# Weights loaded straight to the place of their low parts, and bias rows brought in by TensorE

**Trace summary.** How to read it: one execution, slowest core, us unless ns; L and a number is a source line. 1 busy time by engine, 2 the same in 40 slices (tenths; PEclk the granted TensorE clock), 3 DMA queues, 4 the chain that set the end, 5 groups by cost and what they waited for, 6 DMA issues and landing times.

```text
span 197.4 us, 4692 instructions; the slowest of 8 cores (192.5 to 197.4 us)
## 1 busy us (share of the span) xinstructions
PE 170.9 (87%) x1824; PEld 134.3 (68%) x1824; DVE 136.5 (69%) x395; ACT 88.8 (45%) x192; POOL 73.1 (37%) x103
## 2 busy tenths in 40 slices
PE   6989658999999986979997989899848959999993
PEld 3667436689999973738843744477726825999992
DVE  5259782777396889797779976925879983575511
ACT  5035663394455441614942545384242116635450
POOL 6038700451043680362891253094055050151130
PEclk9999995899999998587999999999999965899999
DMA  4898999830000030133000000000000000000101
GB/s 139 238 294 169 198 220 311 262 88 21 5 0 0 3 108 2 24 139 105 1 3 0 3 2 3 0 3 0 3 0 3 0 0 7 0 3 0 53 0 53
DMA packets 7733, 12.16 MB, mean 62 GB/s; under 512 B 1440, under 2 KB 2976, under 8 KB 7712
## 3 DMA queue, kind: packets, MB, share of 16 engines
q1 hardware_dynamic: 7712, 11.87, 21.3%
HBM read 11.34 MB, written 0.52 MB: 60 GB/s over the span
## 4 chain that ended last, share of the span: by engine, by line
PE 59%; DVE 16%; DMA 10%; ACT 4%; issue 4%; SPq 3%; POOL 2%; POOLq 0%
PE bank L822 51%; DVE masked L1368 8%; DMA stage<-in_wo 4%; DMA ctx_cv<-in_cv 3%; SPq L594 3%; DMA stage<-in_w 3%; PE bank L942 3%; PE bank L902 2%; ACT probs L1129 2%; PE bank L976 1%; DVE tops L1355 1%; PE bank L1039 1%; ACT cprobs L1119 1%; DVE stream L1412 1%; DVE heads_out L1405 1%
## 5 line engine op out<-in xcount | busy, mean ns | idle before, releaser
L1368 DVE CUSTOM_DVE_ANT_0 masked<-bank,mask 128x128 f32<-128x128 f32 (+3 forms) x64 | 27.7, 484 | 3.9 <-PE bank L822 3.9
L1129 ACT ACTIVATE probs<-bank 128x384 f32<-128x384 f32 (+1 forms) x48 | 21.8, 539 | 8.8 <-PE bank L822 8.7
L1153 ACT ACTIVATE gelu<-bank,cols 128x256 f32<-128x256 f32 x32 | 15.2, 477 | 23.2 <-PE bank L822 23.2
L1544 POOL TENSOR_TENSOR hid_lo<-gelu,hid_hi 128x256 fp32r<-128x256 f32 x12 | 9.0, 751 | 39.2 <-DVE hid_hi L1419 21.6
L1101 ACT ACTIVATE turned_hi<-bank 128x256 fp32r<-128x256 f32 x28 | 10.4, 388 | 21.3 <-PE bank L902 21.0
L822 PE MATMUL bank<-turned_hi,up_w_hi 128*128 128x256 f32 x64 | 19.2, 300 | 0.0
L822 PE MATMUL bank<-down_w_hi,hid_hi 128*128 128x256 f32 x64 | 18.4, 287 | 0.0
L822 PE MATMUL bank<-turned_hi,up_w_lo 128*128 128x256 f32 x64 | 18.3, 286 | 0.0
L822 PE MATMUL bank<-turned_lo,up_w_hi 128*128 128x256 f32 x64 | 18.3, 286 | 0.0
L822 PE MATMUL bank<-down_w_hi,hid_lo 128*128 128x256 f32 x64 | 18.1, 282 | 0.0
L822 PE MATMUL bank<-down_w_lo,hid_hi 128*128 128x256 f32 x64 | 17.9, 280 | 0.0
(11 more groups left out here) (150 smaller groups left out, 452.7 us busy)
## 6 DMA issues: line engine op xcount, KB each, us to landing
stage<-in_w SPq DMA_DIRECT2D x16, 256.0 KB, 3.6
rows_bc<-in_rows SPq DMA_DIRECT2D x1, 896.0 KB, 8.4
norm_rows<-in_norm SPq DMA_DIRECT2D x3, 256.0 KB, 6.8
stage<-in_x SPq DMA_DIRECT2D x2, 256.0 KB, 4.7
stage<-in_wq SPq DMA_DIRECT2D x2, 256.0 KB, 4.9
ctx_ck<-in_ck SPq DMA_DIRECT2D x2, 256.0 KB, 5.5
ctx_rows<-in_ctx_rows SPq DMA_DIRECT2D x2, 256.0 KB, 6.7
ctx_cv<-in_cv SPq DMA_DIRECT2D x2, 256.0 KB, 6.8
```

The source lines that it names most:

```text
L1129: last = nc.scalar.activation(probs[unit("probs", step)][:, 0:width], banks_of(("score", h, g, b))[j][:, 0:width], ACT.Exp, scale=SCALE)
L1153: last = nc.scalar.activation(into[:], src[:, 0:TH], ACT.Gelu_apprx_tanh, bias=col("b11" if l else "b10", c))
L1368: last = nc.vector.tensor_tensor_reduce(masked[:, n % 2, 0:n_keys], banks_of(("peak", h, g, i))[j][:, 0:n_keys], mask[:, 512 - n_keys:], 1 ...
L1544: last = nc.gpsimd.tensor_tensor(hid[u][1][:], gelu[u][:], hid[u][0][:].bitcast(F32), ALU.subtract)
```

**Old kernel.**

| what | value |
|---|---|
| median of 3 runs | 199.53 us (198.17 to 210.87) |
| the profiled execution, its own time | 200.03 us |
| its span on the slowest core | 197.4 us |
| PE busy | 170.9 us (87%) |
| DVE busy | 136.5 us (69%) |
| ACT busy | 88.8 us (45%) |
| POOL busy | 73.1 us (37%) |
| HBM read | 11.34 MB |
| chain that ended last | PE 59%, DVE 16%, DMA 10%, ACT 4% |

**Reference program.**

```python
# layer 0: cross attention and FFN
x = x + attend(x @ Wq + bq, ctx @ Wk + bk, ctx @ Wv + bv) @ Wo + bo
x = x + gelu(x @ W1 + b1) @ W2 + b2
# layer 1: causal self attention, cross attention (both with rope), FFN
h = ln1(x); x = x + causal(rope(h @ wq + bq), rope(h @ wk + bk), h @ wv + bv) @ wo + bo
h = ln2(x); x = x + attend(rope(h @ cq + bcq), rope(ctx @ ck + bck), ctx @ cv + bcv) @ co + bco
h = ln3(x); x = x + gelu(h @ fc1 + b) @ fc2 + b
```

**Patch.** The staging buffers go. A weight piece is loaded into the memory of its low part; the high part is copied from it, and the low part is written over it in place. A weight that takes the memory of an earlier one now has that wait on its load, no longer on its split. The rows for bq0, bk0, bv0, bck1, bcv1, bo0 and b20 come as one row of 7 x 256 (7 KB, before 896 KB) into a tile that is zero on the other partitions, and an f32 matmul with a tile of ones adds them into the bank or, for bo0 and b20 ("spread"), writes them out for ScalarE to copy. Three ones matmuls of 512 columns stand at the start, before four. There are 12 buffers for probabilities (before 10). The chunks of an FFN's up and down products need no longer come in order, and cflip/ckeys/heads can be drained by ScalarE. The order of loads is another: ck1 and cv1 come behind wv1, before right behind w20. The tables of nudges and moves are other ones, so the order of each engine's program is other too. The filling matmuls in the diff are issued for no step (FILL_SPARE is 10**9).

```diff
-LOADS = ["x0", "wq0", "row_q0", "ident", "ctx", "ck0", "ctx_rows0", "x1", "cv0", "wo0", "fetch0", "rows_early", "cols",
-         "w10", "fetch1", "w20", "ck1", "ctx_rows1", "ctx_cos", "ctx_sin", "cv1", "norm1", "wq1", "wk1", "wv1", "rope_cos", "rope_sin",
-         "rows_late", "behind", "wo1", "norm2", "cq1", "co1", "w11", "norm3", "w21"]
+LOADS = ["x0", "wq0", "small", "ctx", "ck0", "ident", "x1", "cv0", "wo0", "fetch0", "cols", "w10", "w20", "fetch1", "norm1",
+         "wq1", "wk1", "rope_cos", "rope_sin", "rows_late", "wv1", "ck1", "cv1", "ctx_cos", "ctx_sin", "behind", "wo1", "norm2",
+         "w11", "norm3", "w21", "cq1", "co1"]
...
+        def loaded(name, shape, c=ctx):
+            hi = sb(f"{name}_hi", shape, F32R, c)
+            with ExitStack() as inner:
+                whole = sb(f"{name}_whole", shape, c=inner)
+            return [hi, sb(f"{name}_lo", shape, F32R, c), whole]
...
-                    u = unit("stage", step)
-                    for read in readers_before("stage", step):
-                        sp.wait_ge(*read)
-                    sp.dma_start(stage[u][:], d[w][j]).then_inc(stage_loaded[u], 16)
+                    if w == "w11":
+                        for end in latest(*[end_of("pe", ("up", 0, h, c)) for h in range(HALVES) for c in range(FC)]):
+                            sp.wait_ge(*end)
...
+                    sp.dma_start(piece_of(W[w][2], w, j), d[w][j]).then_inc(piece_loaded[w, j], 16)
...
+            def small_row(out, name, stop):
+                return mm(out, ones[:, 0:P], small[:, SMALL.index(name), :], True, stop)
...
-            for n in range(4):
-                mm(banks[7][:], ones[:, 0:P], ones, True, True)
+            for n in range(3):
+                mm(banks[7][:], ones[:, 0:P], ones[:], True, True)
...
+                    pe.wait_ge(const_loaded["small"], 16)
+                    small_row(out[:, 0:D], ("bk0", "bck1")[step[1] // 2], False)
...
+                    small_row(out[:, 0:D], ("bv0", "bcv1")[step[1] // 2], False)
...
+                    if l == 0:
+                        pe.wait_ge(const_loaded["small"], 16)
+                        small_row(out[:, 0:D], "bq0", False)
...
+                elif kind == "spread":
...
+                    for n, name in enumerate(ROWS[N_LATE_ROWS:]):
+                        last = small_row(out[:, n * D:(n + 1) * D], name, True)
...
-            nc.vector.memset(ones, 1.0).then_inc(own["ones"], 1)
+            nc.vector.memset(ones[:], 1.0).then_inc(own["ones"], 1)
+            nc.vector.memset(small[:], 0.0).then_inc(own["small"], 1)
...
-                    last = nc.vector.tensor_tensor(piece_of(W[w][1], w, j), stage[u][:],
+                    last = nc.vector.tensor_tensor(piece_of(W[w][1], w, j), piece_of(W[w][2], w, j),
                                                    piece_of(W[w][0], w, j).bitcast(F32), ALU.subtract)
...
-                 follows=("up", l, h, c - 1) if c else None, hid=[(("down", l, h, c), 0)])
+                 follows=("up", l, h, 0) if c else None, hid=[(("down", l, h, c), 0)])
```

More of the change, by code:

```diff
@@ L54 @@
 N_LATE_ROWS = 7
-CTX_ROWS = ["bk0", "bv0", "bck1", "bcv1"]
+SMALL = ["bq0", "bk0", "bv0", "bck1", "bcv1", "bo0", "b20"]
 CTX_W = ["ck0", "ck1", "cv0", "cv1"]
-CONSTS = ("ident", "ctx", "cols", "ck0", "row_q0", "ctx_rows0", "ctx_rows1", "cv0", "rows_early", "ck1", "cv1", "ctx_cos", "ctx_sin",
-          "behind", "rope_cos", "rope_sin", "rows_late", "norm1", "norm2", "norm3")
+CONSTS = ("small", "ident", "ctx", "cols", "ck0", "cv0", "ck1", "cv1", "ctx_cos", "ctx_sin", "behind", "rope_cos", "rope_sin",
+          "rows_late", "norm1", "norm2", "norm3")
@@ L104 @@
 }
-CONST_TIME = {"ident": 350, "ctx": 430, "cols": 80, "ck0": 850, "ck1": 850, "cv0": 850, "cv1": 850, "row_q0": 430,
-              "ctx_rows0": 850, "ctx_rows1": 850, "rows_early": 850, "rows_late": 2800, "norm1": 850, "norm2": 850,
-              "norm3": 850, "behind": 350}
+CONST_TIME = {"small": 500, "ident": 350, "ctx": 430, "ck0": 720, "ck1": 720, "cv0": 720, "cv1": 720, "rows_late": 2300,
+              "norm1": 750, "norm2": 750, "norm3": 750, "behind": 350}
 PEAK_TIME = {128: 223, 256: 432, 384: 650, 512: 858}
@@ new lines @@
+    ("cmax", 2, 0, 0, 1): -44066, ("const", "ck0"): 6978, ("const", "ck1"): 16559, ("const", "cols"): 6784,
+    ("const", "ctx"): 8692, ("const", "ctx_sin"): 29363, ("const", "rope_cos"): 15857, ("const", "rows_late"): -19759,
+    ("const", "small"): 30125, ("cpeak", 0, 1, 0): 39070, ("dexp", 0, 1, 0, 2): -47713, ("down", 0, 0, 5): -112536,
+    ("down", 0, 1, 0): -15637, ("down", 0, 1, 3): -70577, ("down", 0, 1, 6): -70609, ("down", 2, 0, 3): -55396,
+    ("down", 2, 0, 4): -53884, ("down", 2, 1, 4): -40515, ("fetch", 0): 9117, ("heads", 0, 0, 1): -10210,
@@ new lines @@
+    ("heads", 0, 1, 1): -37543, ("heads", 1, 1, 0): 17753, ("heads", 1, 1, 1): -28926, ("hid", 0, 1, 2): 41199,
+    ("hid", 0, 1, 5): 42685, ("hid", 0, 1, 6): 22316, ("kflip", 1, 0, 0): -50930, ("max", 0, 0, 0, 0): 28186,
+    ("max", 0, 0, 0, 1): 20104, ("max", 0, 0, 0, 2): 27573, ("max", 0, 0, 0, 3): 28919, ("max", 0, 0, 1, 0): 28101,
+    ("max", 0, 0, 1, 2): 27348, ("max", 0, 0, 1, 3): 27314, ("max", 0, 1, 1, 1): -47169, ("max", 0, 2, 1, 0): 67758,
+    ("max", 0, 2, 1, 1): 67140, ("max", 0, 2, 1, 2): -11541, ("max", 0, 2, 1, 3): 68492, ("max", 0, 3, 1, 0): 24455,
@@ new lines @@
+    ("peak", 1, 2, 1): 2427, ("peak", 1, 3, 0): -23341, ("peak", 1, 3, 1): 9730, ("qflip", 0, 1, 1): 140724,
+    ("qflip", 1, 1, 0): 15382, ("qflip", 2, 0, 0): -45110, ("rope", 1, 1, 0): 83061, ("rows", 1, 0, 1): -49596,
+    ("scale", 2, 0, 0): -52725, ("score", 0, 1, 0): -42589, ("score", 1, 0, 0): 58069, ("score", 1, 0, 1): 9615,
+    ("shift", 0, 0, 0): 700, ("shift", 1, 0, 1): -5657, ("shift", 1, 1, 1): 1025, ("shift", 2, 1, 0): -126590,
+    ("tokens", 1, 0, 0): -11458, ("tokens", 1, 0, 1): -13842, ("tokens", 1, 1, 0): 27537,
[8 rows of a table added]
@@ L209, in engine_parts_of @@
     if kind == "const":
-        return [(e, CONST_TIME.get(step[1], 80) if e == "dma" else t) for e, t in KINDS[kind]]
+        return [(e, CONST_TIME.get(step[1], 180) if e == "dma" else t) for e, t in KINDS[kind]]
     if kind == "max":
@@ L214, in engine_parts_of @@
         return [("pe", 109), ("dve", 600)]
+    if kind == "heads" and step[1] == 0:
+        return [("pe", 1142), (MOVED.get(step, "dve"), 260 if step in MOVED else 340)]
     if kind in QUERIES_ONLY and step[1] != 1:
@@ L273, in lay_down @@
         add, bank = self.add, self.bank
-        before = None
+        over = {"w11": [("up", 0, h, c) for h in range(HALVES) for c in range(FC)],
+                "w21": [("down", 0, h, c) for h in range(HALVES) for c in range(FC)],
+                "cq1": [("heads", 1, h, i) for h in range(HALVES) for i in range(TPH)],
+                "co1": [("values", h) for h in range(HALVES)],
+                "norm3": [("norm", 1, h, i) for h in range(HALVES) for i in range(TPH)]}
         for name in LOADS:
@@ L277, in lay_down @@
                 for j in range(N_PIECES[name]):
-                    add(("wload", name, j), follows=before, stage=[(("wsplit", name, j), -1)])
-                    before = ("wload", name, j)
-            else:
-                load = ("fetch", int(name[-1])) if name.startswith("fetch") else ("const", name)
-                add(load, [("norm", 1, h, i) for h in range(HALVES) for i in range(TPH)] if name == "norm3" else [],
-                    follows=before)
-                before = load
-        for w in WEIGHTS:
-            for j in range(N_PIECES[w]):
-                over = {"w11": [("up", 0, h, FC - 1) for h in range(HALVES)],
-                        "w21": [("down", 0, h, FC - 1) for h in range(HALVES)],
-                        "cq1": [("heads", 1, h, i) for h in range(HALVES) for i in range(TPH)],
-                        "co1": [("values", h) for h in range(HALVES)]}.get(w, [])
-                add(("wsplit", w, j), [("wload", w, j)] + over)
+                    add(("wload", name, j), over.get(name, []))
+                    add(("wsplit", name, j), [("wload", name, j)])
+            else:
+                add(("fetch", int(name[-1])) if name.startswith("fetch") else ("const", name), over.get(name, []))
+        bank(("spread",), deps=[("const", "small")])
         add(("clear_pads",))
@@ L312, in early @@
     def early(self):
-        return [("rows", 0, h, i) for h in range(HALVES) for i in range(TPH)] + [("cflip", 2), ("cvals", 2)]
+        return [("rows", 0, h, i) for h in range(HALVES) for i in range(TPH)] + [("cflip", 2), ("cvals", 2), ("spread",)]
     def split_done(self, w, pieces=None):
@@ L345, in attention @@
                  deps=([("turn", "x", l, h, i)] if l else self.split_done(f"x{h}") + [("clear_pads",)])
-                 + [("const", "rows_late" if l else "row_q0")] + sum((self.split_done(w) for w in names), []))
```

(115 more changed lines are left out.)

149 lines of the change are left out of this document (68 added, 81 removed), and 25 rows, old and new, of tables (MOVED, NUDGE).

**Forecast.** The load stream was taken to bound the first 40 us. The first stage's -2.2 - 2.3 + 1.9 = -2.6 us and 0.9 us gained later made -3.5 us: 196.0 us, range 192.5 to 200.0 us.

**Outcome.** New time over old: 1.0155, so slower.

The change made the kernel slower. The changed kernel took 201.53 us (median of 4 runs, 200.15 to 203.49), the kernel before 199.54 us; the ratio is 1.0155 (95% interval 1.0084 to 1.0226). A second measurement gave 1.0093 (1.0036 to 1.0149). Both intervals lie above 1; that the loss is over 2% is not shown.

The account below looks back on a forecast made before the run.

Parts of the forecast that it names:

- Clearing the small tile delays the loads behind it by about 1 us, hidden by the bytes saved: At the start: clearing the bias rows' tile delays later loads about 1 us, hidden by 0.9 MB less to load.
- The 2.2 us wait for cv1: TensorE at 30.3 us, ahead of layer 0's FFN: the wait for cv1's load leaves the path, -2.2 us.
- the half clock behind it: TensorE after the cv1 wait: with no gap, 4.69 us of work at clock 0.50 takes half, -2.3 us.
- Half of the 3.8 us of bias matmuls: First stage: eight added f32 matmuls, 0.47 us each, half in idle time and 1.9 us on the path.
- The shorter run of ones matmuls: Start of TensorE: fewer ones matmuls gain nothing, since the first heads wait for the split of x0.
- the freer order of FFN chunks and two more probability buffers: Behind 40 us: these may close some waits on VectorE's maxima, given 0.9 us of gain.
- The way to a slower kernel that was named: Layer 0's attention: bias matmuls on VectorE's chain, gap and half clock stay, later 2 us wait; 202 us, slower chance 0.08.

**Why the prediction was wrong.**

The forecast was 196.0 us, 1.8% faster; measured was 1.6% slower (0.9% in a second measurement). The main cause is the late start of all loads. The bias row's load is the first entry of SyncE's queue, and it waits until VectorE has cleared the row's tile at 3.33 us, so the first big load is issued at 3.76 instead of 0.79 us. With that one load moved to the fifth place the kernel took 0.9972 of before's time. With the same hold put into the kernel before, that kernel took 1.0184 of its time.

In what follows, stage times are means over the eight cores in one profiled execution. The "first score product" opens layer 0's attention, the "first wo product" follows it, and both are matmuls on TensorE.

- "Clearing the small tile delays the loads behind it by about 1 us, hidden by the bytes saved": this is the step that failed, in size and in kind. The first load came 2.56 us later and the first big one 2.97 us, since the clearing of 128 x 1792 elements took 1.55 us and began only at 1.78 us, behind that of the ones, and since the planner's new order puts the bias row, and no longer x0, at the head of the queue. It was not hidden: the saved 0.9 MB shorten the end of the stream, and what comes first in it is not sooner for that. On the slowest core TensorE stood still for 4.0 us, and its clock then fell to half for about 3.4 us (granted 0.57 from 12 to 16 us), which it hadn't before in this place. With the row fifth the first wo product came 3.3 to 3.9 us earlier.
- The 2.2 us wait for cv1 was to go because cv1 loses its place ahead of layer 0's FFN, and the half clock behind it was to go too, together 4.5 us: the wait and the half clock went, but not for this reason. The products of ck1 and cv1 stayed ahead of the first wo product (at 32.55 and 27.15 us on the slowest core); what changed is that the load of cv1 is issued at 16.05 in place of 23.65 us. From the first score product to the first wo product the cores took 18.7 and 18.1 us in two profiles of the changed kernel, and 22.2 us before, or 20.6 us in the kernel before with its loads held. So 2 to 4 us were won, and the 4.5 us were over-sized: they were read from one core, and two of the eight had no half clock in the first 40 us.
- Half of the 3.8 us of bias matmuls was put on the path, 1.9 us. There are ten such matmuls and not eight in the first stage, as those of ck1 and cv1 stayed in it. A second set of eight made the kernel 1.1 to 2.3 us longer on the slowest core and 1.4 us by the mean span, so the share was about right or somewhat too large. What the first set costs was not measured by itself.
- The shorter run of ones matmuls was to gain nothing: borne out in the changed kernel, where TensorE was idle soon behind them. The reason that was given, that the first heads wait for the split of x0, does not fit the kernel before: on its slowest core the splits of x0 and wq were done at 5.45 us, and TensorE went from the ones matmuls to the first wq product at 6.68 us without a wait.
- Behind 40 us the freer order of FFN chunks and two more probability buffers were to give 0.9 us: under-sized, and the FFN part had the wrong sign. From the first score product of layer 1 to the end it took 119.4 us before and 116.8 us after, 2.6 us less (119.5 us in the kernel before with its loads held). The FFN of layer 0 took 1.3 us more, from the first wo product to the FFN's end 33.7 and then 35.0 us, of which 0.9 us came back before layer 1's first score product. Which of the changes brought the 2.6 us was not tested.
- The way to a slower kernel that was named, for 202 us (bias matmuls on the attention's chain, a gap with half clock, a later wait), had a gap with half clock right and its cause wrong. That its time lies near the measured 201.5 us is luck.

A part of the start was not foreseen at all: the new order has ScalarE copy the spread bias rows ahead of its split of x0, and TensorE make the context's keys ahead of the first heads. With the bias row fifth, x0's split still waited behind a copy for which ScalarE stood 3.26 us until TensorE had made its rows. The Trainium skill, in "TensorE: Matmul & The Clock Gate", section "Architectural detail: the array is 16× 32×32, not 1× 128×128", states that the queues of ScalarE and VectorE are strictly first in, first out; the trace agrees, the split started at 8.34 us right behind that copy at 7.84 us, though its load had been issued at 1.23 us and had landed at 4.54 us. With this order put back the first wq product came at 7.3 in place of 10.3 us, but the first wo product came no earlier, and the time stayed within the noise (1.0021 and 0.9917 against 0.9972 of before's), so this order cost nothing that was measured.

What stays open is why the kernel with its loads in time is only level with the kernel before (mean span 193.2 against 192.8 us). Against the profile of before its first score product comes 3.9 us later (17.0 against 13.0 us). From there to the first wo product it takes 3.7 us less, from there to layer 1 0.3 us more, and through layer 1 2.6 us less, so its end comes 2.1 us earlier. But the profiled execution of before had a mean span 1.8 us above that of its other runs, and in which stage that lies is not known, so the 3.7 us may be too large by up to as much. Bringing forward the first wq products (by 3.0 us), VectorE's first maxima on top of them (by 1.7 us) or the copy of the last weight piece alone (by 2.3 us) moved the first wo product by +0.8, +1.2 and -0.45 us. All three together were not tried. Two of these kernels, the one with only the order within the engines put back and the one with 1.15 MB of rows that nothing needs before 70 us loaded behind the last weight piece, took 0.9917 and 0.9911 of before's time with intervals below 1, but by the mean span they lie 0.0 and 0.5 us below before. So what is left of a gain is under 1%, if there is one.

**What to carry to other kernels.**

A load that waits for an engine must not stand first in a queue that brings everything else: look at what the first entry of the queue waits for, and when the engine it waits for gets there. Bytes saved shorten a full stream at its end, while a late start moves all that hangs on it, and it can cost the clock as well. When one step of a start is brought forward and nothing is gained, others may end close behind it, so price such a start by a shift of the whole. And read the order of each queue out of the program or its trace before costing a change that finds the order anew: here the list in the source had cv1 behind wv1, and the queue had it ahead.

**What the runs showed of the hardware.**

On the changed kernel's slowest core a wait of 4.0 us on TensorE was followed by half clock (granted 0.57 from 12 to 16 us, products of 0.42 in place of 0.28 us). The length of the wait alone did not decide it: in the same execution core 5 fell to 0.50 from 11 to 14 us behind a wait of 2.07 us, core 0 stayed at 1.00 behind one of 3.49 us, and in the second profile core 4 stayed at 1.00 behind one of 3.67 us. The mean granted clock of the first 40 us was below 1.00 on seven of eight cores (0.91 or 0.96) and on six in the second profile (0.91 to 0.96), and 1.00 on all eight with the bias row fifth. This is a part of the cost: on the cores that stayed at full clock the first wo product came 2.6 to 3.0 us later than with the row fifth, about as much as the 2.97 us by which the big loads were late, and on the others 3.5 to 4.0 us later in the mean.

The slowest core also hid a part of the loss: the median time of before lay 3.9 to 4.9 us above its mean span, that of the changed kernel 3.2 and 4.1 us. In the one measurement that has both for both kernels, the loss was 0.9% by the slowest core and 1.5% by the mean span (195.7 against 192.7 us).
